# Second layer of a graph network: source features as TensorE's weights, four blocks' count tiles moving in one matmul

**Profiler page.** How to read it: one execution, slowest core, us unless ns; L and a number is a source line. 1 busy time by engine, 2 the same in 40 slices (tenths; PEclk the granted TensorE clock), 3 DMA queues, 4 the chain that set the end, 5 groups by cost and what they waited for, 6 DMA issues and landing times.

```text
span 468.8 us, 19794 instructions
## 1 busy us (share of the span) xinstructions
PE 448.8 (96%) x7890; PEld 433.2 (92%) x7890; DVE 394.9 (84%) x1177; ACT 209.9 (45%) x705; POOL 183.7 (39%) x435
## 2 busy tenths in 40 slices
PE   5869999999999989999999999999999999999996
PEld 4849899999999988999999999989999999999995
DVE  4696999999999498788888888868988888888885
ACT  1148888899898654333333444332112121121211
POOL 7874557548576104454444444431111101111100
PEclk9789999999999999999999999999999999999999
DMA  3249734134130000011111111100000200020011
GB/s 75 61 98 162 115 90 124 32 99 116 22 99 3 3 7 3 20 27 26 25 25 27 24 26 27 25 8 3 2 3 2 48 3 1 3 47 3 5 29 21
DMA packets 36264, 17.99 MB, mean 38 GB/s; under 512 B 30144, under 2 KB 34848, under 8 KB 36173
## 3 DMA queue, kind: packets, MB, share of 16 engines
q1 hardware_dynamic: 34687, 14.53, 14.3%
q0 software_dynamic: 768, 2.04, 1.8%
q10 hardware_dynamic: 718, 0.16, 0.2%
HBM read 8.01 MB, written 5.50 MB: 29 GB/s over the span
## 4 chain that ended last, share of the span: by engine, by line
PE 88%; DMA 4%; POOL 2%; DVE 2%; issue 1%; SPq 1%; ACT 1%; DVEq 0%; POOLq 0%; ACTq 0%
PE diff L1265 35%; PE slab L1168 22%; PE iota_bank L1265 17%; PE diff L1151 5%; PE diff L1221 2%; DMA work<-mixed 2%; PE diff L1217 1%; PE diff L1230 1%; DMA mixed<-rows_table 1%; PE turn_t L1197 1%; PE slab L1197 1%; DMA rows_table<-tile 1%; PE diff L1262 1%; DMA late<-in_dst_dram,begin_i 1%; PE slab L1265 1%
## 5 line engine op out<-in xcount | busy, mean ns | idle before, releaser
L1168 PEld LDWEIGHTS slab<-hots,los 128*128 128x128 fp8e4 x2352 | 116.2, 97 | 13.1 <-ACT hots L1323 1.5
L1168 PE MATMUL slab<-hots,los 128*128 128x98 fp8e5 x2352 | 122.3, 208 | 1.8 <-ACT hots L1323 1.8
L719 POOL TENSOR_TENSOR work<-work,h 128x64 f32<-128x64 f32 x97 | 31.2, 322 | 203.9 <-DVE work L1017 203.9
L1265 PE MATMUL diff<-late,mixed 128*128 128x128 f16 x1567 | 99.7, 219 | 0.0
L1265 PEld LDWEIGHTS diff<-late,mixed 128*128 128x128 fp8e4 x1567 | 94.4, 99 | 0.4
L1265 PE MATMUL diff<-los,mixed 128*128 128x129 f16 x1470 | 90.1, 220 | 0.0
L1265 PEld LDWEIGHTS diff<-los,mixed 128*128 128x128 fp8e4 x1470 | 84.7, 98 | 0.0
L1323 ACT ACTIVATE hots<-diff 128x400 int32<-128x400 f32 x147 | 69.6, 516 | 6.9 <-PE diff L1151 6.9
L1330 ACT ACTIVATE words<-slab 128x441 uint16<-128x441 f32 x98 | 58.9, 601 | 17.8 <-PE slab L1168 16.4
L929 DVE TENSOR_SCALAR mixed<-words 128x400 int32<-128x400 int32 x192 | 64.1, 374 | 0.0
L1265 PE MATMUL iota_bank<-late,tile 128*128 128x128 f16 x784 | 50.8, 219 | 0.0
(11 more groups left out here) (219 smaller groups left out, 627.2 us busy)
## 6 DMA issues: line engine op xcount, KB each, us to landing
rows_table<-tile SPq DMA_DIRECT2D x6, 504.0 KB
mixed<-rows_table SPq DMA_DIRECT2D x6, 504.0 KB, 4.4
x_sb<-in_x_dram SPq DMA_DIRECT2D x4, 384.0 KB
out_dram<-x_sb SPq DMA_DIRECT2D x8, 128.0 KB
los<-in_dst_dram SPq DMA_DIRECT2D x1, 750.0 KB
work<-mixed SPq DMA_TRANSPOSE x40, 2.3
rows_table<-tile SPq DMA_DIRECT2D x1, 360.0 KB
mixed<-rows_table SPq DMA_DIRECT2D x1, 360.0 KB, 4.5
```

What stands on the lines that cost most here:

```text
L719: nc.gpsimd.tensor_tensor(out=pair[a][:, 1], in0=s_sum[a], in1=h[:, b], op=ALU.mult).then_inc(product_ready, 1)
L1168: ins = nc.tensor.matmul(to, lows[u // 2 % LOS_RING][:, u % 2 * ULOWS + low], pairs, start=(step == 0), stop=(step == USTEPS - 1), skip_gr ...
L1265: ins = nc.tensor.matmul(bank(n)[:, 0:width], tiles[home(n)][:, q], parts[:, q, 0:width], start=(q == 0), stop=(q == BLOCKS - 1))
```

**Old kernel.**

- time, median of 3: 470.26 us
- profiled execution: 470.54 us, span 468.8 us
- TensorE busy: 448.8 us, 96%
- VectorE busy: 394.9 us, 84%
- ScalarE busy: 209.9 us, 45%
- GpSimd busy: 183.7 us, 39%
- mean granted TensorE clock: 0.989
- TensorE's share of the chain that ended last: 88%

**Reference program.**

```python
def _ngcf_conv(x, W1, W2, src, dst, n):
    deg_out = clip(segment_sum(ones, src), 1.0)
    deg_in = clip(segment_sum(ones, dst), 1.0)
    norm = rsqrt(deg_out[src] * deg_in[dst])
    msg = (x[src] @ W1 + x[src] * x[dst] @ W2) * norm[:, None]
    return x @ W1 + segment_sum(msg, dst)

h = maximum(_layernorm(x), 0.0)
h = relu(_ngcf_conv(h, W1_1, W2_1, src, dst, n))
out = x + _ngcf_conv(h, W1_2, W2_2, src, dst, n)
```

**Modification.**

- In the second layer the roles swap: for each of 49 source blocks the features (128 x 128, fp16) are the weights, and the count tiles of four target blocks (512 columns, fp8) move. Thirteen sets: twelve of four blocks, one of one. Results come out transposed, features on the partitions.
- The two halves now lie on different partitions: ScalarE copies each half to the other half's partitions, and VectorE adds (`sum_halves`). Own features h and h times root degree are prepared for two blocks at a time (`split_couple`), transposed by DMA, and added by GpSimd (`add_couple`); VectorE joins them with the sums. Four fp32 matmuls weigh a set, and two VectorE operations scale it and add x (`finish_set`).
- The search for full words goes from VectorE to ScalarE: one `activation` with an accumulated output for each block (`find_full`), and one reduction over 49 numbers at the end.
- Two homes of four tiles each take the place of five homes of one. `los`, `hots` and `mixed` become parts of one array. Blocks 2 and 3 of the second layer are unpacked within the first, a field at a time beside positions 36 to 43.
- Output is stored after sets, with bounds at blocks 16, 32, 44, 48 and 49.

The diff's core:

```diff
@@ -74,6 +74,10 @@
 LNQ = 10
 EARLY = 26
 LATE = 43
+AT_ONCE = 4
+SETS = [(b, min(b + AT_ONCE, BLOCKS)) for b in range(0, BLOCKS, AT_ONCE)]
+COUPLES = (BLOCKS + 1) // 2
+HOMELEN = Q * 64
...
+    set_at = [KEYLEN + STACKLEN + BLOCKS * PITCH0 + 56, KEYLEN + STACKLEN - 2 * HOMELEN]
+    set_homes = [[arena[:, at + i * HOMELEN:at + (i + 1) * HOMELEN] for i in range(AT_ONCE)] for at in set_at]
+    set_words = [[a.bitcast(I32).rearrange("p (q c) -> p q c", c=32) for a in homes] for homes in set_homes]
+    set_tiles = [arena[:, at:at + AT_ONCE * HOMELEN].bitcast(FP8).rearrange("p (b q c) -> p b q c", b=AT_ONCE, c=128) for at in set_at]
...
+    FOUND_AT = [0] + [min(5 * m + 4, BLOCKS) for m in range(13)]
+    EXTRA_FIELDS = {36 + i: (2 + i // 4, i % 4) for i in range(8)}
+
+    TURN_LAST, WEIGH_LAST, WEIGH_SET = 9, 16, 26
+
+    def set_bank(m):
+
+        b0, b1 = SETS[m]
+        return acc[(m + 1) % 3][:, 0:(b1 - b0) * 128].rearrange("p (b e) -> p b e", e=128)
...
+            for k in range(COUPLES):
+                sp.wait_ge(couple_ready, k + 1)
+                if k > 1:
+                    sp.wait_ge(couple_added, k - 1)
+                sp.dma_start_transpose(couple_t[k % 2].rearrange("p r k c -> p (r k) c"),
...
             pool.wait_ge(rdo_kept, 1)
-            for n in range(POSITIONS - 1):
-                if n == BLOCKS:
-                    low_part(n - 1)
+            def split_couple(k):
+                b0, b1 = 2 * k, min(2 * k + 2, BLOCKS)
+                count = b1 - b0
+                pool.wait_ge(z_used, b1)
+                if k > 0:
+                    pool.wait_ge(couple_ready, k)
+                nc.gpsimd.tensor_tensor(out=h_root[:, 0:count], in0=h[:, b0:b1],
+                                        in1=root[:, b0:b1].unsqueeze(2).to_broadcast([128, count, D]),
+                                        op=ALU.mult).then_inc(root_h_ready, 1)
+                pool.wait_ge(couple_high, k + 1)
+                mine = couple[k % 2][:, 0:count]
+                nc.gpsimd.tensor_tensor(out=mine[:, :, 1, 0:D], in0=h_root[:, 0:count], in1=mine[:, :, 0, 0:D], op=ALU.subtract)
+                nc.gpsimd.tensor_tensor(out=mine[:, :, 1, D:2 * D], in0=h[:, b0:b1], in1=mine[:, :, 0, D:2 * D],
+                                        op=ALU.subtract).then_inc(couple_ready, 1)
+
+            def add_couple(k):
+                pool.wait_ge(couple_in[k % 2], 16 * (k // 2 + 1))
+                pool.wait_ge(acc_ready, BLOCKS - 1)
+                if k >= AT_ONCE:
+                    pool.wait_ge(joined, (k - AT_ONCE) // 2 + 1)
+                at = 2 * k % AT_ONCE
+                nc.gpsimd.tensor_tensor(out=turned_h[k // 2 % 2][:, at:at + 2], in0=couple_t[k % 2][:, :, 0],
+                                        in1=couple_t[k % 2][:, :, 1], op=ALU.add).then_inc(couple_added, 1)
+
+            for n in range(BLOCKS):
                 product(n)
-                if n < BLOCKS:
-                    factors(n)
+                factors(n)
                 if 2 <= n < 5:
                     low_part(n - 2)
-                if 4 <= n < BLOCKS:
+                if n >= 4:
                     for m in finished_beside(n):
                         low_part(m)
+            low_part(BLOCKS - 1)
+            for k in range(2):
+                split_couple(k)
+            for k in range(2):
+                add_couple(k)
+            for m in range(len(SETS)):
+                couples = range(2 * m + 2, min(2 * m + 4, COUPLES))
+                for k in couples:
+                    split_couple(k)
+                for k in couples:
+                    add_couple(k)
...
             def unpack(n, fields=range(4)):
-                if n >= 5:
+                if n >= BLOCKS + 2 * AT_ONCE:
+                    dve.wait_ge(set_done, (n - BLOCKS) // AT_ONCE - 1)
+                elif n >= BLOCKS + AT_ONCE:
+                    dve.wait_ge(acc_ready, BLOCKS)
+                elif 5 <= n < BLOCKS:
...
-            for n in range(TOGETHER + 1, POSITIONS + 1):
+            for n in range(TOGETHER + 1, BLOCKS):
                 for m in finished_beside(n):
                     finish(m)
-                if n == BLOCKS:
+                sums(n)
+                if n < BLOCKS - 1:
+                    unpack(n + 3, (0, 1))
+                    low_turned(n)
+                    unpack(n + 3, (2, 3))
+                if n in EXTRA_FIELDS:
+                    b, field = EXTRA_FIELDS[n]
+                    unpack(BLOCKS + b, (field,))
+
+            def sum_halves(m):
+                size = SETS[m][1] - SETS[m][0]
+                dve.wait_ge(half_moved, m + 1)
+                if m == 0:
+                    dve.wait_ge(z_ready, BLOCKS)
+                if m > 1:
+                    dve.wait_ge(set_z_ready, m - 1)
+                nc.vector.scalar_tensor_tensor(pair_t[m % 2][:, 0:size], set_bank(m), unscale1[:, 0:1], other_half[:, 0:size],
+                                               ALU.mult, ALU.add).then_inc(sum_t_ready, 1)
+                dve.wait_ge(sum_t_ready, m + 1)
+                dve.wait_ge(couple_added, min(2 * m + 2, COUPLES))
+                for half, op in ((slice(0, 64), ALU.add), (slice(64, 128), ALU.mult)):
+                    ins = nc.vector.tensor_tensor(out=pair_t[m % 2][half, 0:size], in0=pair_t[m % 2][half, 0:size],
+                                                  in1=turned_h[m % 2][half, 0:size], op=op)
+                ins.then_inc(joined, 1)
+
+            def finish_set(m):
+                b0, b1 = SETS[m]
+                size = b1 - b0
+                dve.wait_ge(set_z_ready, m + 1)
+                dve.wait_ge(sum_t_ready, m + 1)
+                z = turn_z[(m + 1) % 2][:, 0:size * D].rearrange("p (b f) -> p b f", f=D)
+                mine = z_scaled[m % 2][:, 0:size * D].rearrange("p (b f) -> p b f", f=D)
+                v(nc.vector.tensor_tensor(out=mine, in0=z, in1=rdi[:, b0:b1].unsqueeze(2).to_broadcast([128, size, D]),
+                                          op=ALU.mult))
+                nc.vector.tensor_tensor(out=x_sb[:, b0:b1], in0=mine, in1=x_sb[:, b0:b1], op=ALU.add).then_inc(y_ready, 1)
+
+            for m in range(len(SETS)):
+                ahead = range(*SETS[m + 1]) if m + 1 < len(SETS) else ()
+                if m > 0:
+                    sum_halves(m - 1)
+                for b in ahead[:1 if m == 0 else 2]:
+                    unpack(BLOCKS + b)
+                if m == 0:
+                    low_turned(BLOCKS - 1)
+                    finish(BLOCKS - 1)
                     dve.wait_ge(root_ready, BLOCKS)
                     nc.vector.tensor_reduce(out=totals[:, 1:2], in_=deg_in[:], axis=AX.X,
                                             op=ALU.add).then_inc(totals_ready, 1)
-                if n < POSITIONS - 1:
-                    if n >= BLOCKS:
-                        dve.wait_ge(z_used, min(n - BLOCKS + 1, BLOCKS))
-                    sums(n)
-                    if n + 3 < POSITIONS:
-                        unpack(n + 3, (0, 1))
-                    if n < BLOCKS:
-                        low_turned(n)
-                    if n + 3 < POSITIONS:
-                        unpack(n + 3, (2, 3))
-                for b in LARGEST_BESIDE.get(n, ()):
-                    if b > 1:
-                        dve.wait_ge(largest_taken, b - 1)
-                    nc.vector.tensor_tensor(out=largest[:], in0=largest[:] if b > 1 else flat_words[:, 0:Q * SLOTS],
-                                            in1=words[:, b].rearrange("p q s -> p (q s)"),
-                                            op=ALU.max).then_inc(largest_taken, 1)
...
+                else:
+                    if m == len(SETS) - 1:
+                        sum_halves(m)
+                    finish_set(m - 1)
+                for b in ahead[1 if m == 0 else 2:]:
+                    unpack(BLOCKS + b)
+                if m == len(SETS) - 2:
+                    dve.wait_ge(fulls_found, BLOCKS)
+                    nc.vector.tensor_reduce(out=totals[:, 2:3], in_=fulls[:], axis=AX.X, op=ALU.add).then_inc(totals_ready, 1)
+            finish_set(len(SETS) - 1)
...
-                parts, width = (parts0, 2 * D + 1) if layer == 0 else (parts1, 2 * D)
                 pe.wait_ge(tile_ready, n + 1)
                 pe.wait_ge(s_ready, n - 2)
-                if n == BLOCKS:
-                    pe.wait_ge(parts1_ready, BLOCKS - 2)
                 for q in range(BLOCKS):
-                    if n == BLOCKS and q == BLOCKS - 2:
-                        pe.wait_ge(parts1_ready, BLOCKS - 1)
-                    if n == BLOCKS and q == BLOCKS - 1:
-                        break
-                    if n == BLOCKS + 1 and q == AHEAD:
-                        pe.wait_ge(parts1_ready, BLOCKS)
-                        nc.tensor.matmul(bank(BLOCKS)[:, 0:width], tiles[home(BLOCKS)][:, BLOCKS - 1],
```

(161 more changed lines are left out.)

126 lines of the change are left out of this document (37 added, 89 removed).

**Predicted.** TensorE bounds the second layer: twelve sets 126.1 us, ten weighings 8.5, block 48's turn and weighing 0.5, last block 2.8; 137.9, 14.2 less. With 1.8 for tail and unpacking, 470.3 - 14.2 + 1.8 = 457.9; predicted 458 us, range 454.5 to 464.5.

**Outcome.** Change in run time: +0.53%.

| | before | after |
|---|---|---|
| time, median | 471.26 us (7 executions) | 473.19 us (7 executions) |
| ratio after / before | | 1.0053, 95% interval 1.0031 to 1.0074 |
| profiled execution: time, span | 470.54, 468.8 us | 474.58, 470.0 us |
| first to last matmul of the second layer | 311.77 to 463.91 = 152.1 us | 313.71 to 462.53 = 148.8 us |
| last matmul to the last VectorE operation (`flag`) | 463.91 to 466.00 = 2.1 us | 462.53 to 466.49 = 4.0 us |

The kernel is slower by half a per cent, and about 15 us above the 458 us that were forecast (14.3 us when each is set against the kernel before that was timed with it: 1.9 us more, where 12.4 less were forecast).

A forecast was written before the change was run, and what follows sets the result against it.

The forecast's parts named there:

- TensorE sets the pace: Second layer: TensorE was to stay the bound, though not by much, with VectorE at about 9 of 11.4 us a set.
- A 400-column matmul: Second layer: 0.417 ns a column, from two 400-column matmuls, gave 0.213 to 0.216 us for 512 columns; 0.2145 was used.
- A set with its weighing: Second layer, four blocks on TensorE: 49 matmuls of 0.2145 us, 10.5 us, plus about 0.85 of weighing; 11.4 us.
- VectorE's 9 us a set: Second layer: unpacking 5.3 us a set on average, new passes 3.5 us, search pass gone; about 9 of 11.4 us.
- The tail: After the last matmuls: moving halves, summing, joining, weighing and scaling one after the other, about 1.5 us more than before.
- ten sets between matmuls: Second layer, TensorE's stream: ten sets weighed between matmuls, about 0.85 us each, 8.5 us.
- The 0.3 us for more unpacking in the first layer: First layer: the extra unpacking placed there may cost 0.3 us.
- The check on other engines: Second layer: asked whether another engine takes over; VectorE's work summed to about 9 of 11.4 us a set, so TensorE stays.
- The way to the other side: Late joins make TensorE wait at matmul 26, 1.3 us in each of twelve sets: 473 us; no separate chance given.
- No gain at all: Whole kernel: same time was given a chance of 0.03 and slower 0.04, against 0.93 for faster.

**Why the kernel came out slower, where 12 us less were forecast.**

**Main cause.** The second layer did not get the gain of its matmuls, because ScalarE, which takes its work in program order, handed over the first set's sums late. TensorE waited 7.1 us for them in the middle of the second set, and ran at the lower clock afterwards, which cost 2.3 us more; that set lasted 21.0 us where the later ones last 11.4. With only the order of ScalarE's work changed (the first set's halves moved ahead of everything else, no search pass beside the first set, three beside the second) the second layer went from 148.8 to 143.3 us and the time from 0.5% above the kernel before to 0.8% below it (466.98 us against 470.82); 5.5 us of the 9.6 that this set lost came back. With nothing changed but the four search passes beside the first set put off, the wait fell from 7.1 to 2.4 us, and the time to 469.36 us (470.95 for the kernel before beside it).

**What was right.** TensorE sets the pace in the steady part. A 400-column matmul was used to price a 512-column one at 0.2145 us; it came out at 0.2158 (22 in 4.91 us, less the 0.379 of a single one's length, over 21), 0.8 us too little over the layer (the 0.17 us that a second 400-column matmul added are 0.425 ns a column, where the forecast went on with 0.417; measured were 0.421). A set with its weighing was put at 11.4 us and takes 11.4. VectorE's 9 us a set fitted beside it: busy 9.4 of 11.6 us. The tail was put at 1.5 us more and came to 1.9. One term was miscounted: the forecast weighed ten sets between matmuls, but the code and the timeline have eleven, 0.84 us each. So the layer's 148.8 us, against 137.9 forecast, are 9.6 us of stall and low clock, 0.8 of the eleventh weighing and 0.8 of the matmul's price, while the rest cancels. The 0.3 us for more unpacking in the first layer cannot be seen: that layer took 137.1 us before and 137.2 after, and 136.1 to 138.3 in variants that leave it alone.

**The step that failed first.** The check on other engines added up busy time per set (about 9 of 11.4 us on VectorE) and stopped there. It did not walk the chain at the transition: ScalarE, GpSimd and the transposes start with nothing prepared when the second layer begins, and at that moment ScalarE's queue holds two couples (own features of two blocks each, for which it waits on GpSimd) and four search passes of 1.17 us ahead of the operation that releases TensorE. The way to the other side that the forecast named, a join so late that TensorE waits for it in the middle of a set, is what happened, but in one set instead of twelve, with 7.1 us instead of 1.3, and with the clock on top. No gain at all had been given chances of 0.03 and 0.04, which was too little. That this way was priced at 473 us and 473.2 were measured is luck: twelve waits of 1.3 us are not what the trace shows.

**The step that was missing.** Nothing was forecast for what follows the last operation. From there to the measured time it was 4.5 us before and 8.1 us in the changed kernel. Of the difference 0.7 us lie inside the span and 2.8 outside. Inside it, the traffic of the last output stores ends 1.5 us after the last VectorE operation instead of 0.9; the blocks from 44 on are now stored at the very end. Outside it, all seven profiles of the changed kernel and its variants show a second round of code loads at the end and the kernel before only one. 128 instructions that never run, added on each engine, lengthened the time outside the span from 4.6 to 5.0 us. The time outside is what turned a small gain into a small loss: the median span of the changed kernel was 468.5 us and that of the kernel before 469.1 (nineteen executions timed beside the first variants), while the changed kernel's time was 2 us longer. The Trainium skill, "Runtime: NRT & Kernel Launch", section "Instruction fetch mechanics", says that a taken branch to a target outside the pieces already loaded makes the engine wait for a load of the target. By that rule a branch over the general path, which the kernel takes once the flag is read, would pay for a round of loads at the end. The traces are in line with it, with loads 0.6 to 1.2 us past the span in the kernel before, but none shows the branch itself. That a second round is due to the new place of the code was not shown: with unexecuted instructions added so that each engine's code ends at the same place within a piece as before, the time was 474.56 us, and two rounds remained.

**The sum for the profiled executions.** After minus before is 4.0 us: 1.9 from a later start of the second layer, 3.3 less in the layer, 1.9 more in the tail, 3.5 more at the end. Of the later start 1.8 us are there when the first layer begins, before any of the second layer's operations, and variants that change nothing up to there start their second layer anywhere from 311.2 to 313.3 us; so it is of the size by which executions differ and explains nothing.

**What stays open.** After the reordering a wait of 2.65 us is left in the third set, behind GpSimd, the transposes and three search passes of 1.17 us that still stand ahead of the second set's halves; no run took either away. The number of rounds of code loads at the end is not explained.

**What to carry to other kernels.**

When work is grouped into larger sets, price the first set apart from the steady ones: write down, for each engine in order, what stands ahead of the one operation that releases the bottleneck, and put background work such as searches behind it. Busy shares that fit on average say nothing about the pipeline's filling. Moving one operation forward can carry the stall to the next set, as it did here; the whole queue has to be laid out again. And compare the measured time with the span: where they drift apart, the cost is not in the profile's instructions.

**What the runs showed of the hardware.**

- The granted clock fell after TensorE had been idle for 7.1 us (mean 0.71 over the next 7.7 us) and for 4.9 us (0.59 over 7.7 us), but after an idle stretch of 2.40 us, and in one execution after 2.65 us, it stayed at 1.00; in another execution of the same order, with 2.58 us of idling, it fell to a mean of 0.76 over the next 7 us. The weighing after a fall took 1.97 us instead of 1.00, as at half the clock (1.2 GHz instead of 2.4).
- VectorE's join over 64 partitions x 512 float32 took 0.79 us each, longer than the sum over 128 partitions of the same length, which took 0.75 with one operand from PSUM. The two are different operations, but half the partitions did not make the join any shorter.
- The search on ScalarE costs 1.17 us a block (1.04 and a readout of 0.19, overlapping a little) where VectorE needed 0.62. In a steady set ScalarE, with five of them, was busy 8.0 of 11.6 us.
- 128 instructions on each engine that never run lengthened the time outside the span, from a median of 4.6 us to 5.0, and with the reordered ScalarE work from 3.95 to 5.2. Why they do is not shown.
